# Three-layer graph network: layer two's dense passes split by features, not by blocks of nodes

## What was changed

In layer two a pass took 20 of the 40 blocks of nodes and all 256 features. Now it takes all 40 blocks and 128 of the features. A unit has 2 (source blocks) x 3 (planes) x 5 matmuls of 512 columns, where it had 2 x 2 (feature halves) x 3 x 3 of 512, 512 and 256 columns. Its row load is 128 KB where it was 256 KB, its load of counts 1280 KB where it was 640 KB, and the planes that VectorE makes have 256 values a partition where they had 512. The sums of a pass lie in five PSUM banks where they lay in six. ScalarE's copy at the end of the first pass now covers all 2560 nodes, and waits until 10 bodies of gathered sums are added. The constants that test the input for irregular edges follow.

```diff
-PASS_HBS = [DENSE[0] // HB] + [d // HB // PASSES for d in DENSE[1:]]
+PASS_HBS = [DENSE[0] // HB, DENSE[1] // HB, DENSE[2] // HB // PASSES]
+SETTLED = 10
...
-        for layer, width in ((1, HID), (2, OUT_C)):
+        for layer, width in ((1, HID // PASSES), (2, OUT_C)):
...
-            copies = [-(-DENSE[0] // 512)] + [PASSES * (3 - k) * -(-PASS_HBS[k] // 8) for k in (1, 2)]
+            copies = [-(-DENSE[0] // 512)] + [PASSES * -(-PASS_HBS[k] // 8) for k in (1, 2)]
...
-        def dense_ps(layer, f, b):
-            return ps[:, (3 + b, 2 + f * 3 + b, 3 + b)[layer], :]
+        def dense_ps(b):
+            return ps[:, 3 + b, :]
...
                 pairs = PASS_HBS[layer] // 2
-                sp.dma_start(row.rearrange("p (s c) -> p s c", s=2), rows[:, ds(unit * 2, 2), :]).then_inc(s_unit_rows[b], 16)
-                sp.dma_start(counts, by_source[:, p * pairs:(p + 1) * pairs, ds(unit * (2 * PAIR), 2 * PAIR)]).then_inc(s_unit_counts[b], 16)
+                first = p * pairs if layer == 2 else 0
+                half = p * P if layer == 1 else 0
+                sp.dma_start(row.rearrange("p (s c) -> p s c", s=2), rows[:, ds(unit * 2, 2), half:half + P]).then_inc(s_unit_rows[b], 16)
+                sp.dma_start(counts, by_source[:, first:first + pairs, ds(unit * (2 * PAIR), 2 * PAIR)]).then_inc(s_unit_counts[b], 16)
...
                     if p == PASSES - 1:
                         act.wait_ge(s_acc[layer], BODIES[layer] * PER_BODY[layer])
-                    for f in range(3 - layer):
-                        for b, h in enumerate(range(0, n, 8)):
-                            wide = (min(h + 8, n) - h) * HB
-                            to = (p * n + h) * HB
-                            nc.scalar.activation(big[:, f, to:to + wide], dense_ps(layer, f, b)[:, 0:wide],
-                                                 ACT.Copy).then_inc(s_dense, 1)
+                    elif layer == 1:
+
+                        act.wait_ge(s_acc[layer], SETTLED * PER_BODY[layer])
+                    for b, h in enumerate(range(0, n, 8)):
+                        wide = (min(h + 8, n) - h) * HB
+                        to = h * HB if layer == 1 else (p * n + h) * HB
+                        nc.scalar.activation(big[:, p if layer == 1 else 0, to:to + wide], dense_ps(b)[:, 0:wide],
+                                             ACT.Copy).then_inc(s_dense, 1)
...
                 for s in range(2):
-                    for f in range(width // P):
-                        of = s * width + f * P
-                        for k, plane in enumerate((high, middle, low)):
-                            for b_, at in enumerate(range(0, nodes, 512)):
-                                wide = min(512, nodes - at)
-                                last = nc.tensor.matmul(dense_ps(layer, f, b_)[:, 0:wide].rearrange("p (h c) -> p h c", c=PAIR), plane[:, of:of + P],
-                                                        counts[:, at // PAIR:(at + wide) // PAIR, s * PAIR:(s + 1) * PAIR],
-                                                        start=starts and s == 0 and k == 0, stop=ends and s == 1 and k == 2)
+                    for k, plane in enumerate((high, middle, low)):
+                        for b_, at in enumerate(range(0, nodes, 512)):
+                            wide = min(512, nodes - at)
+                            last = nc.tensor.matmul(dense_ps(b_)[:, 0:wide].rearrange("p (h c) -> p h c", c=PAIR), plane[:, s * P:(s + 1) * P],
+                                                    counts[:, at // PAIR:(at + wide) // PAIR, s * PAIR:(s + 1) * PAIR],
+                                                    start=starts and s == 0 and k == 0, stop=ends and s == 1 and k == 2)
```

More of the change, by code:

```diff
@@ L584, in gnn_kernel @@
         CONSTS = 6
-        def dense_ps(layer, f, b):
-            return ps[:, (3 + b, 2 + f * 3 + b, 3 + b)[layer], :]
-        assert DENSE[0] <= 5 * 512 and PASS_HBS[1] <= 3 * 8 and PASS_HBS[2] <= 5 * 8
+        def dense_ps(b):
+            return ps[:, 3 + b, :]
+        assert DENSE[0] <= 5 * 512 and PASS_HBS[1] <= 5 * 8 and PASS_HBS[2] <= 5 * 8 and HID == PASSES * P
         block = ctx.enter_context(nc.Block())
@@ L974, in _ @@
                 wide = min(512, DENSE[0] - at)
-                nc.scalar.activation(big[:, 1, at:at + wide], dense_ps(0, 0, b)[:, 0:wide], ACT.Copy).then_inc(s_dense, 1)
+                nc.scalar.activation(big[:, 1, at:at + wide], dense_ps(b)[:, 0:wide], ACT.Copy).then_inc(s_dense, 1)
             def evacuate_z(n, u, t):
@@ L1118, in dense_unit @@
                 nodes = PASS_HBS[layer] * HB
-                width = 2 * table[layer].shape[1] // 2
                 pe.wait_ge(s_unit_split, (u + units_before(layer)) * 2 + 2)
@@ L1571, in say_irregular @@
                                                 op0=ALU.is_lt, op1=ALU.mult))
-                    link(V.tensor_scalar(wrong[:, 1, :], first_node[:, :], d / PASSES if layer else 0.0, None, ALU.is_lt))
-                    link(V.scalar_tensor_tensor(out=wrong[:, 1, :], in0=step_no[:, :], scalar=t, in1=wrong[:, 1, :],
+                    settled, after = ((0.0, t), (d, t + SETTLED * PER_BODY[1]), (d / PASSES, t))[layer]
+                    link(V.tensor_scalar(wrong[:, 1, :], first_node[:, :], settled, None, ALU.is_lt))
+                    link(V.scalar_tensor_tensor(out=wrong[:, 1, :], in0=step_no[:, :], scalar=after, in1=wrong[:, 1, :],
                                                 op0=ALU.is_ge, op1=ALU.mult))
```

## What the kernel has to compute

```python
h = relu(layernorm(x))                       # 12500 nodes, 128 features
for Wl, bl, Wr in (128->256, 256->256, 256->128):   # three layers
    agg  = segment_sum(h[src], dst, 12500)   # 200000 edges, sorted by dst; low nodes have most edges
    mean = agg / max(deg, 1)
    h    = mean @ Wl + bl + h @ Wr           # batch norm and relu after layers one and two
return x + h
```

## Where the time went without the edit

| | before |
|---|---|
| median (3 runs) | 3752.6 us (3749.85 to 3757.27) |
| profiled execution, its own time | 3760.55 us |
| profiled execution, span | 3758.4 us |
| TensorE busy over the span | 87% |
| GpSimd busy over the span | 69% |
| VectorE busy over the span | 50% |
| ScalarE busy over the span | 19% |
| mean granted TensorE clock | 0.869 |
| DMA traffic | 744.22 MB, 198 GB/s |

### One profiled run, no edit

How to read it: one execution, slowest core, us unless ns; L and a number is a source line. 1 busy time by engine, 2 the same in 40 slices (tenths; PEclk the granted TensorE clock), 3 DMA queues, 4 the chain that set the end, 5 groups by cost and what they waited for, 6 DMA issues and landing times. The chain is left out here.

```text
span 3758.4 us, 65937 instructions
## 1 busy us (share of the span) xinstructions
PE 3269.8 (87%) x19058; PEld 2182.3 (58%) x19058; DVE 1877.9 (50%) x5255; ACT 718.2 (19%) x1438; POOL 2584.8 (69%) x2650
## 2 busy tenths in 40 slices
PE   3367777776999979899999999999897999999996
PEld 3256553333555557666676666666686655555553
DVE  7678667776788745333333333333282333333333
ACT  1225558883000015200000000000004000000003
POOL 5677776665777740377777777777653777777777
PEclk8577557887999989899898999999798999999995
DMA  5524456667777761866666666666549988889764
GB/s 138 154 86 173 170 193 255 252 264 240 202 199 200 204 212 54 274 186 186 181 189 181 180 183 185 188 181 183 197 127 294 270 234 240 231 236 242 214 182 163
DMA packets 769400, 744.22 MB, mean 198 GB/s; under 512 B 56551, under 2 KB 688249, under 8 KB 763754
## 3 DMA queue, kind: packets, MB, share of 16 engines
q1 hardware_dynamic: 671448, 521.86, 46.2%
q0 software_dynamic: 92832, 219.11, 20.5%
q10 hardware_dynamic: 4978, 1.59, 0.2%
HBM read 568.91 MB, written 173.44 MB: 198 GB/s over the span
## 5 line engine op out<-in xcount | busy, mean ns | idle before, releaser
L836 POOL DMA_INDIRECT ring<-table,idx_now x2416 | 2378.9, 985 | 846.0 <-issue 718.1
L1492 DVE TENSOR_TENSOR big<-big,ps 128x32 f32 (+1 forms) x2416 | 483.8, 200 | 1551.2 <-PE ps L1085 1089.4
L1129 PE MATMUL ps<-area 128*128 128x512 f16 (+2 forms) x5018 | 1075.2, 372 | 1.2 <-ACT big L1011 1.2
L1085 PE MATMUL ps<-onehot,ring 128*128 128x32 f32 x6592 | 880.8, 290 | 193.8 <-DMA ring<-table,idx_now 92.9
L1085 PEld LDWEIGHTS ps<-onehot,ring 128*128 128x128 f32 x6592 | 867.0, 211 | 250.4 <-issue 193.7
L1129 PEld LDWEIGHTS ps<-area 128*128 128x128 bf16 x5018 | 522.2, 108 | 485.2 <-issue 109.2
L947 ACT ACTIVATE idx_now<-idx_all 128x5 int32 (+3 forms) x516 | 106.1, 207 | 2522.8 <-PE ps L1085 2489.4
L1101 PE MATMUL ps<-area 128*128 128x392 f16 (+2 forms) x1808 | 373.8, 364 | 129.2 <-ACT big L961 78.8
L961 ACT ACTIVATE big<-ps 128x784 f16<-128x784 f32 x544 | 419.6, 821 | 131.6 <-PE ps L1101 126.9
L1591 DVE TENSOR_TENSOR area<-ps,area 128x1024 f16<-128x1024 f16 x454 | 392.5, 920 | 40.3 <-PE ps L1101 38.2
L1101 PEld LDWEIGHTS ps<-area 128*128 128x128 f16 x1808 | 174.3, 131 | 304.3 <-ACT big L961 178.5
(11 more groups left out here) (156 smaller groups left out, 1885.1 us busy)
## 6 DMA issues: line engine op xcount, KB each, us to landing
edge_count<-big SPq DMA_DIRECT2D x34, 3136.0 KB, 10.3
area<-edge_count SPq DMA_DIRECT2D x98, 1088.0 KB, 6.7
area<-edge_count SPq DMA_DIRECT2D x98, 640.0 KB
big<-edge_count SPq DMA_DIRECT2D x32, 1280.0 KB
ring<-table,idx_now POOLq DMA_INDIRECT x2416
area<-table SPq DMA_DIRECT2D x98, 256.0 KB
ring<-input SPq DMA_DIRECT2D x98, 256.0 KB, 2.6
input<-ring SPq DMA_DIRECT2D x48, 512.0 KB, 3.8
```

The costliest lines, as they stand in the source:

```text
L836: pool.indirect_dma_start(out=ring[:, g * n + j, 0:width], out_offset=None, in_=table[layer][:, :], in_offset=bass.IndirectOffsetOnAxis(ap ...
L1085: last = nc.tensor.matmul(to[:, m * W:(m + 1) * W], ring[:, k, m * P:(m + 1) * P], onehot[:, k, :], start=True, stop=True)
L1129: last = nc.tensor.matmul(dense_ps(layer, f, b_)[:, 0:wide].rearrange("p (h c) -> p h c", c=PAIR), plane[:, of:of + P], counts[:, at // PA ...
L1492: V.tensor_tensor(sums, sums, step, ALU.add).then_inc(s_acc[layer], 1)
```

## Measured

Change in run time: -0.21%.

| | before | after |
|---|---|---|
| median | 3754.95 us (3743.41 to 3766.25, 20 runs) | 3747.31 us (3731.70 to 3761.61, 20 runs) |
| ratio, with its 95% interval | 1 | 0.9979 (0.9969 to 0.9988) |
| profiled execution, its own time / span | 3760.55 / 3758.4 us | 3731.70 / 3729.8 us |
| layer two, from the first gather's start to the last one's end | 1128.8 us | 1113.2 us |
| layer three, the same | 825.6 us | 824.9 us |

The change is worth 7.6 us by the medians (4.5 to 11.6 us by the interval). The two profiled executions differ by 28.6 us, which is more than the change: the one of after is the fastest of its runs, and its layer one, which the change leaves alone, took 11.1 us less from first to last gather (1220.9 against 1232.0 us). So only layer two is read from the two traces.

A forecast was written before the change was run, and what follows sets the result against it. The prediction took GpSimd's row gathering to bound layer two: 17 us gained on gathers, some 4 us given back by larger first loads, net 13 us from 3752.6 us to 3740 us, range 3720 to 3764 us.

The forecast's parts named there:

- GpSimd, not TensorE, sets layer two's pace: Layer two: GpSimd's row gathering sets the pace, 880 gathers a stage at 1.284 us each, POOL busy 610.7 of 800 us.
- GpSimd waits 7.9 us for indices before the change: Layer two, 800 us window: of POOL's 190.4 us idle, 7.9 us is waiting for indices, 182.4 us its own issue gaps.
- The 24 ns by which layer two's gathers were longer than layer three's: Gathers of 979 ns in layer two against 955 ns in layer three: the difference read as GpSimd stalls behind VectorE's long splits.
- The rival that the 1 KB rows of a gather cost the time: Layer two's gathers: the 24 ns belong to the 1 KB rows, time stays about 3753 us; chance of same 0.28.
- 17 us for it: Layer two: gain if the change takes most of the gather stalls, 880 times 0.02 us.
- TensorE's fewer matmuls lie off the path: Layer two's dense units: 30 matmuls instead of 36 save some TensorE overhead, but off the path.
- 230 GB/s and a DMA share of 0.83: Layer two's DMA: estimated after 50 MB more traffic, up from 186 GB/s and a share of 0.65.
- The larger first loads give back 4 us at the stage's start: Start of layer two: first three units load 1.4 MB each in place of 0.9 MB, costing some 4 us.
- a little slack: TensorE in layer two: called 100% busy, but at a granted clock of 0.94, which hides some slack.
- The way to the other side: Layer two: doubled counts delay rows and TensorE; POOL waits 0.7 us in 44 bodies, 31 us, about 3784 us; slower 0.20.
- the forecast gain of 13 us: Whole kernel: net of 17 us from shorter gathers and some 4 us given back at layer two's start, to 3740 us.

## Review

### Why the prediction was right in direction, and where it fell short

The main cause: layer two is paced by GpSimd, which issues 880 gathers one after the other, and VectorE's splits (the two operations that cut a dense unit's rows into bf16 planes) held some of them up. A gather usually takes 0.95 us; one of over 1.0 us is called late here. The change halved the splits (684 and 739 ns to 421 and 449 ns), and late gathers cost 7.9 us where they had cost 28.5 us, 20.6 us less. Of this 5.4 us in one profile, and in a second one 12.6 of 23.1 us, went into a new wait for TensorE. By the medians the kernel gained 7.6 us, a ratio of 0.9979 (0.9969 to 0.9988). "Stage" below is layer two from its first gather's start to its last one's end, 1128.8 us before.

- *GpSimd, not TensorE, sets layer two's pace, though TensorE reads 100% busy.* Right for the kernel before: with a third of TensorE's dense work in layer two left out it took 0.9997 (0.9984 to 1.0009) of its time.
- *GpSimd waits 7.9 us for indices before the change.* Misread, at no cost to the sum: those are usual gaps of 0.30 us that end with new indices. Only one gap of the stage is over 0.35 us, by 0.27 us beyond the usual. So GpSimd hardly waited for indices before the change.
- *The 24 ns by which layer two's gathers were longer than layer three's are stalls behind VectorE's splits.* Right. With the change in place and only the splits made 512 elements wide again, a gather went from 955 back to 976 ns; with only the splits halved in the kernel before, it fell to 953 ns. In the trace of before, 89 of the 103 gathers that had a split in flight 0.15 us after their start were late, and none of the 744 with neither a split nor a one-hot build there. The rival that the 1 KB rows of a gather cost the time falls: the rows kept their size. The lengths of gathers and stages carry this, not the total times: both of those runs took a time (0.9994 and 0.9993 of before) whose interval holds 1 and overlaps the change's own.
- *17 us for it.* A little small: 20.6 and 23.1 us in two profiles, from what late gathers cost.
- *TensorE's fewer matmuls lie off the path.* The kernel before with halved splits kept 36 matmuls a unit, and its stage fell by 12.2 us; in two profiles of the change it fell by 9.6 and 15.6 us. No worth of the fewer matmuls is seen.
- *230 GB/s and a DMA share of 0.83.* They came at 230 GB/s and 0.81. With a unit's load of counts halved again in the changed kernel, the ratio was 0.9982 (0.9969 to 0.9994): the traffic cost nothing that these runs resolve.
- *The larger first loads give back 4 us at the stage's start.* This step failed, and with it the one that TensorE has "a little slack" which can be left out of the sum. No such cost is seen in the stage: the first gap of over 0.35 us between two gathers comes 196 us after its start in one profile and 94 us in the other, and with TensorE's dense work cut by a third the changed kernel's stage was 1106.9 us, no more than 880 gathers of 953 ns with 305 ns between them (880 x 1.258 = 1107.0). What gave back was TensorE. It keeps up with a gather each 1.283 us (1128.8 / 880), but not everywhere with one each 1.26 us: one unit that began at a granted clock of 0.50 (1.2 GHz) took 8.8 us where 6.64 us are usual at 1.00, the sums behind it started late, the next indices were staged late, and GpSimd waited 2.0 us. That cut of TensorE's work took all the waits away and brought the change to 0.9950 (0.9933 to 0.9966) of the time before.
- *The way to the other side, GpSimd waiting for its indices.* The wait came, but by TensorE and not by the counts, and at 5.4 to 12.6 us instead of 31.

Both errors nearly cancel in the sum: some 20 us instead of 17, and 5 to 13 us given back instead of 4. That the forecast gain of 13 us came near is luck to that extent, as the 4 us stood for something else. What stays open is how much of the stage's gain reaches the total: two profiles show 9.6 and 15.6 us in layer two against the one profile of before, the medians 7.6 us with an interval of 4.5 to 11.6. Single executions vary by more than that difference in parts that the change does not touch.

The page "SBUF — State Buffer" of the Trainium skill says under "Who interferes with whom" that a VectorE instruction with two SBUF inputs contends with a GpSimd instruction that reads SBUF. The traces agree: the splits have two such inputs, the gather reads its indices from SBUF, and 89 of 103 were late. In layer one of the trace of before, 31 of 31 gathers that met a VectorE operation of 1.88 us with two SBUF inputs were late, and of 258 that met one of 0.55 to 1.78 us with one input in PSUM none was. No run moved a split's inputs.

### What to carry to other kernels

When an engine issues work back to back, as GpSimd does its 880 gathers of layer two, and one profile's mean is 24 ns longer than another's for the same instruction, look at the single records: a few long ones and what was in flight at their start name the cause. Shorter instructions on the other engine pay twice, in chance and in length: here the late gathers fell from 100 to 54, and what each cost from 0.29 to 0.15 us. Before counting on the whole gain, ask which engine comes next: one that reads 100% busy may have slack, and the test is to cut its work and see whether anything moves, with the improvement in place too. Here a third less dense work for TensorE was worth nothing that its interval shows before the change (0.9997), and brought the ratio from 0.9979 to 0.9950 after it.

### What the runs showed of the hardware

- A GpSimd gather that starts beside a VectorE split waits for the split's end and then still takes about 0.8 us: the one at 2002.04 us in the trace of before ended 0.81 us after the split did, and 0.815 us is the median of the 89 late ones. In that trace, of the 30 gathers during which a split began, but only 0.2 to 0.9 us after their start, none was late, and of the 4 whose split ended within their first 0.1 us none either. So in this trace it is only in its first moments that a gather is held up.
- Layer one, which the change leaves alone, loses more to late gathers than layer two did: in the trace of before 98 of its 880 took over 1.0 us, 61.1 us beyond 945 ns each, half of it in the 31 that met a VectorE operation of 1.88 us with both inputs in SBUF.
- With a third of the changed kernel's dense work gone TensorE's granted clock in layer two fell from 0.93 to 0.81 (1600 to 2100 us) and its busy share from 100% to 92%, and the kernel became faster. In the kernel before the same cut brought 0.91 to 0.81 and 100% to 90%, and its time stayed. Neither the clock nor the busy share told where the slack was.
